# The layer-normed rows are no longer stored: twice x2 comes from the kept xn and a scalar per token

### What is the reference?

```python
h = tok(x)                                   # 4096 x 256
x = layernorm(h)                             # (h - m) / sqrt(v + 1e-5)
xn = rmsnorm(x)                              # eps 1e-6
x2 = x + scan(sigmoid(xn@Wg+bg) * tanh(xn@Wv+bv), 0.001 + 0.998*sigmoid(xn@Wd+bd))
xn2 = rmsnorm(x2)
h3 = h + x2 + (silu(xn2@W_gate) * (xn2@W_up)) @ W_out
y  = h3 + ffn(layernorm(h3))
```

### What does the change do?

The rows x are no longer made. With r = (v + 1e-5)^-0.5 and s = ((1 + 1e-6) v + 1e-11)^-0.5, xn is (h - m) s, so x is xn divided by s/r; the kernel keeps inv = 2 * pin * r * s, with pin = (1 + 1e-6) v + 1e-11, and forms 2 x2 = xn * inv + 2 * scan, where the transposed scan comes out of TensorE doubled already. The RMS epsilon of x2 is multiplied by four, and VectorE makes h + 0.5 * (2 x2). The two powers of the first norm are two instructions of four columns on GpSimd instead of one of eight; the one that xn needs comes first. The third norm writes to xn3 (in the room of x), so its wait, and that of the norm of x2, fall away.

```diff
--- before.py
+++ after.py
@@ -72,14 +72,14 @@
         arena = sb("arena", [P, 18432])
         place = {}
         used = 0
-        for name, size in (("h", 1024), ("x", 1024), ("x2", 1024), ("xn", 1024), ("x3", 512),
+        for name, size in (("h", 1024), ("xn3", 1024), ("x2", 1024), ("xn", 1024), ("x3", 512),
                            ("h3", 2048), ("gvd", 3072), ("seg", 512), ("th", 1024),
                            ("frac", 2048), ("quant", 2048), ("grid", 3072)):
             place[name] = arena[:, used:used + size]
             used += size
         rows = lambda v: v.rearrange("p (t d) -> p t d", d=D)
         h = rows(place["h"])
-        x = rows(place["x"])
+        xn3 = rows(place["xn3"])
         x2 = rows(place["x2"])
         xn = rows(place["xn"])
         x3 = place["x3"]
@@ -136,14 +136,14 @@
         shift = sb("shift", [2 * BITS, 1], I32)
         ones_i = sb("ones_i", [2 * BITS, 1], I32)
         bitmask = sb("bitmask", [2 * BITS, 1], I32)
-        expo = sb("expo", [P, 8])
+        expo = sb("expo", [P, NT])
         quarter = sb("quarter", [P, 1])
         warm = sb("warm", [P, 1])
         st = sb("st", [P, NT, 6])
         mv = sb("mv", [P, NT, 2])
         st3 = sb("st3", [P, NT, 6])
         mv3 = sb("mv3", [P, NT, 2])
-        nmean = sb("nmean", [P, NT])
+        inv = sb("inv", [P, NT])
         pin = sb("pin", [P, 2 * NT])
         scales = sb("scales", [P, 2 * NT])
         ss = sb("ss", [P, NT])
@@ -207,8 +207,8 @@
         carry_rdy = stage("carry_rdy", 1)
 
         sw_lo_rdy = stage("sw_lo_rdy", FS - 1)
-        ln1_step, ln1_rdy, x_rdy, dec_rdy, r2_step, r2_rdy, hx_rdy = (stage(n, k) for n, k in (
-            ("ln1_step", 1), ("ln1_rdy", 1), ("x_rdy", 1), ("dec_rdy", KD), ("r2_step", 1),
+        ln1_step, ln1_rdy, inv_step, inv_rdy, dec_rdy, r2_step, r2_rdy, hx_rdy = (stage(n, k) for n, k in (
+            ("ln1_step", 1), ("ln1_rdy", 2), ("inv_step", 1), ("inv_rdy", 1), ("dec_rdy", KD), ("r2_step", 1),
             ("r2_rdy", 1), ("hx_rdy", 1)))
         ln3_step, ln3_rdy, diff_rdy, ffn_rdy = (stage(n, k) for n, k in (
             ("ln3_step", 1), ("ln3_rdy", 1), ("diff_rdy", FF), ("ffn_rdy", FF)))
@@ -360,25 +360,15 @@
 
                     wait(pool, mv_rdy, i, 1)
                     apart(pool)
-                    nc.gpsimd.tensor_scalar(nmean[:], mv[:, :, 0], -1.0, 0.0, ALU.mult, ALU.add)
                     nc.gpsimd.tensor_scalar(pin[:, 0:NT], mv[:, :, 1], 1.0, LN_EPS, ALU.mult, ALU.add)
                     nc.gpsimd.tensor_scalar(pin[:, NT:], mv[:, :, 1], 1.0 + RMS_EPS, RMS_EPS * LN_EPS, ALU.mult,
                                             ALU.add).then_inc(ln1_step[0], 1)
                     wait(pool, ln1_step, i, 1)
-                    nc.gpsimd.tensor_tensor(scales[:], pin[:], expo[:, 0:2 * NT], ALU.pow).then_inc(ln1_rdy[0], 1)
+                    nc.gpsimd.tensor_tensor(scales[:, NT:], pin[:, NT:], expo[:, 0:NT], ALU.pow).then_inc(ln1_rdy[0], 1)
+                    nc.gpsimd.tensor_tensor(scales[:, 0:NT], pin[:, 0:NT], expo[:, 0:NT], ALU.pow).then_inc(ln1_rdy[0], 1)
                 for f in range(1, FS):
                     if active(first, 1) and f < FS - 1:
                         swiglu_lo(i - 1, f)
-                    if f == FS - 1 and active(first, 0):
-
-                        wait(pool, ln1_rdy, i, 1)
-                        wait(pool, h_rdy, i, 1)
-                        wait(pool, x2_rdy, i, 2, behind=1)
-                        apart(pool)
-                        for t in range(NT):
-                            ins = nc.gpsimd.tensor_scalar(x[:, t], h[:, t], nmean[:, t:t + 1], scales[:, t:t + 1],
-                                                          ALU.add, ALU.mult)
-                        ins.then_inc(x_rdy[0], 1)
                 if active(first, 0):
                     decay(i, 0)
                 if active(first, 1):
@@ -392,12 +382,9 @@
                 if active(first, 0):
                     wait(pool, sq_rdy, i, 1)
                     apart(pool)
-                    nc.gpsimd.tensor_scalar(pin2[:], ss[:], 1.0 / D, RMS_EPS, ALU.mult, ALU.add).then_inc(r2_step[0], 1)
+                    nc.gpsimd.tensor_scalar(pin2[:], ss[:], 1.0 / D, 4 * RMS_EPS, ALU.mult, ALU.add).then_inc(r2_step[0], 1)
                     wait(pool, r2_step, i, 1)
                     nc.gpsimd.tensor_tensor(r2[:], pin2[:], expo[:, 0:NT], ALU.pow).then_inc(r2_rdy[0], 1)
-                if active(first, 0):
-                    wait(pool, xn2_rdy, i, 1)
-                    nc.gpsimd.tensor_tensor(place["x2"], place["x2"], place["h"], ALU.add).then_inc(hx_rdy[0], 1)
                 if first == 0:
 
                     pool.wait_ge(s_whi, 5)
@@ -560,7 +547,7 @@
                     keep_warm(rowb[1], WARM[2], sines3[:, 0])
                 if active(first, 1):
                     wait(pe, xn3_rdy, i - 1, 1)
-                    to_columns(xn, t4_mm)
+                    to_columns(xn3, t4_mm)
                 if first == NCH:
                     down(i, first, 3)
                 elif active(first, 2) and first < NCH:
@@ -877,7 +864,6 @@
                 down_bank = rowb if first == NCH + 1 else [mmb[(FF20 + half) % 4] for half in range(2)]
 
                 def first_stats():
-                    wait(dve, x_rdy, i, 1, behind=1)
                     wait(dve, h_rdy, i, 1)
                     stats(lambda t: h[:, t], st, mv, i, st_rdy, mv_rdy)
 
@@ -890,13 +876,17 @@
                         ins = V.tensor_scalar(xn[:, t], h[:, t], mv[:, t, 0:1], scales[:, NT + t:NT + t + 1],
                                               ALU.subtract, ALU.mult)
                     ins.then_inc(xn_rdy[0], 1)
+                    wait(dve, ln1_rdy, i, 2)
+                    V.scalar_tensor_tensor(out=inv[:], in0=pin[:, NT:], scalar=2.0, in1=scales[:, 0:NT],
+                                           op0=ALU.mult, op1=ALU.mult).then_inc(inv_step[0], 1)
+                    wait(dve, inv_step, i, 1)
+                    V.tensor_tensor(inv[:], inv[:], scales[:, NT:], ALU.mult).then_inc(inv_rdy[0], 1)
 
                 def third_norm(c):
                     wait(dve, ln3_rdy, c, 1)
-                    if active(first, 0):
-                        wait(dve, t1_mm, i, KD)
+                    wait(dve, t4_mm, c, KD, behind=1)
                     for t in range(NT):
-                        ins = V.tensor_scalar(xn[:, t], h3[:, 1 - parity, t], mv3[:, t, 0:1], rstd3[:, t:t + 1],
+                        ins = V.tensor_scalar(xn3[:, t], h3[:, 1 - parity, t], mv3[:, t, 0:1], rstd3[:, t:t + 1],
                                               ALU.subtract, ALU.mult)
                     ins.then_inc(xn3_rdy[0], 1)
 
@@ -972,13 +962,13 @@
                 if active(first, 2):
                     final(i - 2, parity, 0, down_bank[0])
                 if active(first, 0):
+                    wait(dve, inv_rdy, i, 1)
                     for half in range(2):
-                        v = slice(2 * half, 2 * half + 2)
-                        flat = lambda a: a[:, v].rearrange("p t d -> p (t d)")
                         wait(dve, t2_mm, i, half + 1)
-                        wait(dve, x_rdy, i, 1)
-                        V.scalar_tensor_tensor(out=flat(x2), in0=trb[half][:], scalar=0.5, in1=flat(x), op0=ALU.mult,
-                                               op1=ALU.add).then_inc(x2_rdy[0], 1)
+                        for t in (2 * half, 2 * half + 1):
+                            ins = V.scalar_tensor_tensor(out=x2[:, t], in0=xn[:, t], scalar=inv[:, t:t + 1],
+                                                         in1=trb[half][:, t % 2 * D:(t % 2 + 1) * D], op0=ALU.mult, op1=ALU.add)
+                        ins.then_inc(x2_rdy[0], 1)
                 if first == 0:
                     whole_lo(2, st_out, wout, 0.5)
                 if active(first, 1):
@@ -992,8 +982,6 @@
                     interpolate(i - 1, 0)
                 if active(first, 0):
                     wait(dve, r2_rdy, i, 1)
-                    if active(first, 1):
-                        wait(dve, t4_mm, i - 1, KD)
                     for t in range(NT):
                         ins = V.tensor_scalar(xn[:, t], x2[:, t], r2[:, t:t + 1], None, ALU.mult)
                     ins.then_inc(xn2_rdy[0], 1)
@@ -1002,6 +990,8 @@
                         interpolate(i - 1, b)
                     if b == 1 and active(first, 0):
                         lo_parts(i, t3_hi, xta, t3_lo)
+                        V.scalar_tensor_tensor(out=place["x2"], in0=place["x2"], scalar=0.5, in1=place["h"], op0=ALU.mult,
+                                               op1=ALU.add).then_inc(hx_rdy[0], 1)
                 if first == 0:
                     whole_lo(3, st_w1, wf1, QUANT)
```

### What does the profiler show before the change?

One profiled execution on the slowest core, in us unless ns is written; L12 is line 12 of the kernel. 1 busy time (PEld: TensorE's weight loads), 2 busy tenths in 40 slices (PEclk: granted clock), 3 DMA queues, 4 the chain that ended last, 5 costly groups with the idle time before them and its releaser, 6 DMA issues.

```text
span 534.3 us, 8296 instructions
## 1 busy us (share of the span) xinstructions
PE 505.8 (95%) x2728; PEld 424.0 (79%) x2728; DVE 423.1 (79%) x843; ACT 318.4 (60%) x588; POOL 173.4 (32%) x172
## 2 busy tenths in 40 slices
PE   7967999999999999999899999999899999999985
PEld 4335688678998898888798898888798898888974
DVE  6765775579886888769977888779977888789696
ACT  4875433388547673667428674667437764675193
POOL 1041653145324452144324442144324442233000
PEclk8988999999999999999899999999899999999997
DMA  8500000000001000100001000100001000100011
GB/s 262 182 2 0 0 1 0 1 0 2 2 0 41 0 2 2 39 2 0 0 0 40 0 0 1 39 2 0 0 0 40 0 0 1 39 1 0 2 41 39
DMA packets 7869, 10.47 MB, mean 20 GB/s; under 512 B 733, under 2 KB 6942, under 8 KB 7838
## 3 DMA queue, kind: packets, MB, share of 16 engines
q1 hardware_dynamic: 7838, 10.12, 5.8%
HBM read 5.93 MB, written 4.19 MB: 19 GB/s over the span
## 4 chain that ended last, share of the span: by engine, by line
PE 70%; DVE 17%; issue 6%; ACT 4%; POOL 1%; DMA 1%; DVEq 0%; SPq 0%; POOLq 0%; ACTq 0%
PE bank L452 42%; PE bank L486 10%; PE bank L475 10%; PE bank L445 3%; PE bank L432 2%; DVE arena L846 2%; DVE arena L841 2%; DVE arena L909 2%; DVE arena L851 2%; PE bank L581 1%; PE bank L437 1%; DVE wf_lo L819 1%; DVE arena L890 1%; DVE arena L861 1%; DVE bank L857 1%
## 5 line engine op out<-in xcount | busy, mean ns | idle before, releaser
L352 POOL TENSOR_TENSOR sw_lo<-arena,sw_hi 128x512 fp32r<-128x512 f32 x40 | 54.9, 1371 | 107.5 <-ACT sw_hi L702 107.5
L452 PE MATMUL bank<-xt_a_hi,wgu_hi 128*128 128x512 f32 x192 | 76.5, 398 | 1.6 <-DVE arena L909 1.3
L452 PE MATMUL bank<-xt_a_hi,wgu_lo 128*128 128x512 f32 x192 | 75.1, 391 | 0.0
L452 PE MATMUL bank<-xt_a_lo,wgu_hi 128*128 128x512 f32 x192 | 74.8, 389 | 0.0
L745 ACT ACTIVATE arena<-bank,vecs 128x512 int16<-128x512 f32 x64 | 43.6, 685 | 34.9 <-PE bank L452 34.0
L636 ACT ACTIVATE ffn<-arena 128x512 fp32r<-128x512 int16 x64 | 39.2, 625 | 37.4 <-DVE arena L851 37.4
L475 PE MATMUL bank<-wout_hi,sw_hi 128*128 128x256 f32 x192 | 55.6, 290 | 5.0 <-DVE sw_lo L922 3.7
L695 ACT ACTIVATE arena<-bank 128x512 f32<-128x512 f32 x48 | 28.7, 597 | 49.0 <-PE bank L452 41.7
L486 PE MATMUL bank<-wf_hi,ffn 128*128 128x256 f32 x224 | 55.1, 285 | 0.4 <-ACT ffn L636 0.4
L475 PE MATMUL bank<-wout_hi,sw_lo 128*128 128x256 f32 x192 | 55.0, 287 | 0.0
L475 PE MATMUL bank<-wout_lo,sw_hi 128*128 128x256 f32 x192 | 54.8, 286 | 0.0
(11 more groups left out here) (110 smaller groups left out, 1258.7 us busy)
## 6 DMA issues: line engine op xcount, KB each, us to landing
out<-arena SPq DMA_DIRECT2D x7, 512.0 KB, 2.9
arena<-f_w SPq DMA_DIRECT2D x2, 1024.0 KB, 13.0
arena<-w_gu SPq DMA_DIRECT2D x1, 1536.0 KB, 8.2
arena<-w_gvd SPq DMA_DIRECT2D x1, 768.0 KB, 4.8
arena<-w_out SPq DMA_DIRECT2D x1, 768.0 KB, 9.9
out<-arena SPq DMA_DIRECT2D x2, 256.0 KB, 2.1
arena<-ids SPq DMA_DIRECT2D x2, 128.0 KB, 3.4
arena<-w_sine SPq DMA_DIRECT2D x1, 192.0 KB, 3.6
```

Of the source, the lines that this page charges most:

```text
L352: nc.gpsimd.tensor_tensor(sw_lo[:, f % RA], th[:, f % 2], sw_hi[:, f % RA].bitcast(F32), ALU.subtract).then_inc(sw_lo_rdy[0], 1)
L452: mm = pe.matmul(dst, lhs, rhs, start=n == 0, stop=n == len(terms) - 1)
```

### How long did it take before?

| what | value |
|---|---|
| median of three runs | 537.6 us |
| profiled execution | 536.09 us, span 534.3 us |
| TensorE matmul busy | 505.8 us, 95% |
| VectorE, ScalarE, GpSimd busy | 423.1 us (79%), 318.4 us (60%), 173.4 us (32%) |
| granted TensorE clock, mean | 0.971 |
| x2 + h on GpSimd (L400), 128x1024 | 8 times, 33.0 us in all, 4126 ns each |
| rows x on GpSimd (L379), 128x256 | 32 times, 21.0 us in all |
| x2 on VectorE (L980), 128x512 | 16 times, 682 ns each |
| TensorE's longest single waits | 3.0 us for the scan (L960), 2.8 us for xn (L890), both in iteration 0 |
| low part of the FFN's first matrix on VectorE (L819), 128x2048 | 6570 ns, started at 60.27 us |
| wait of gate and up products for L909, once | 1.3 us |

### What was predicted before the run?

TensorE, busy 95% of the span, was taken as the bound. Terms -1.4 + 0.3 + 4.3 - 1.3 + 1.7 = +3.6 us, less about 1 for clock, gave +2.6, 540.2 us; predicted 540.0 us, range 534.8 to 542.2.

### What happened to the run time?

New time over old: 1.0209, so slower.

The changed kernel takes 549.1 us (median of four runs, 547.84 to 549.48), beside 537.7 us for the kernel before on the same chip: a ratio of 1.0209, with a 95% interval of 1.0195 to 1.0224. It is slower, as forecast, but by 11.4 us where 2.4 were forecast, and outside the range.

What follows compares the result with a forecast made beforehand.

Steps and rivals of the forecast that it cites:

- First norm: First norm of chunk 0: without the negated mean and with a shorter power, TensorE's wait of 2.76 us shrinks by about 1.4 us.
- The power of four columns: First norm of chunk 0: a power of four columns, 1.01 us, replaces one of eight, 1.66 us, ahead of xn.
- The negated mean: First norm of chunk 0: this GpSimd instruction of 0.78 us goes, part of the 1.4 us gain.
- A shorter first gap: TensorE's first wait, chunk 0: shortening it may spare some low clock, about 1 us off the sum.
- x2 in four pieces: Making x2 as four instructions costs about 0.3 us back.
- xn2 of chunk 0: Norm of x2, chunk 0: GpSimd's weight subtraction starts first and holds VectorE's xn2, and TensorE with it, about 4.3 us.
- The clock behind that gap: After TensorE's new gap at xn2 of chunk 0, its clock drops again, costing 1.7 us.
- The wait for VectorE's first gate product: After xn2 of chunk 0: VectorE's own weight subtraction is no longer held, giving back the 1.3 us wait for L909.
- That the work which GpSimd loses and VectorE gains lies in slack: Looped iterations: GpSimd's lost 4.1 and 2.6 us and VectorE's added 2 us a chunk do not move the end.
- The way to the other side: Chunk 0: VectorE's first xn2 instruction precedes the subtraction, xn2 is not delayed, about 535.2 us; faster by over 0.3% had 0.30.

### Why was the prediction right about the direction and far off in size?

**The main cause.** The forecast was 540.0 us, 2.4 above the kernel before, and the changed kernel took 549.1. The slowdown of 11.4 us comes from two losses that moving the residual addition from GpSimd to VectorE made: 7.7 us from the scan to h3 of chunk 0, where GpSimd's weight subtraction got ahead of VectorE's xn2, and 4.2 us in the iteration behind the loop, where the addition delayed VectorE. (A gain of 1.9 us from h to the scan, and an h that came 1.9 us later, cancel in the profiles.) With GpSimd's weight subtraction made to wait for xn2 of chunk 0, as it did before, the kernel took 540.1 us instead of 549.1; with the addition also put ahead of the low parts of xn2 in all chunks but the first, where VectorE had stood idle for 1.05 us, it took 534.9 us, which is 0.9963 times its kernel before.

**First norm, said to gain 1.4 us from TensorE's wait for xn: right within 0.2 us, but with its parts mis-sized.** The wait fell from 2.76 to 1.54 us, 1.2 us. The power of four columns took 1.03 us where that of eight took 1.66, as said. The negated mean was said to give 0.78 us and gave 0.3: that was the length of the first GpSimd instruction in the group, and the one that is first now takes 0.78 us as well (from GpSimd's first instruction there to the power went 2.05 us before and 1.78 after). The other 0.3 us was not in the forecast: xn took 1.38 us instead of 1.71, as GpSimd no longer makes the rows x beside it.

**A shorter first gap, said to spare about 1 us of low clock: some 0.6 us, and not each time.** The whole stretch from h to the scan fell by 1.9 us, from 25.59 to 23.67; 1.2 us of that is the wait, and most of the rest is that seven of the steps between the matmuls behind it took 0.43 us, and not nine. The granted clock from 36 to 40 us was 0.81 instead of 0.50. In one profile of the same code it was 0.59 there, and the stretch took 24.74 us.

**x2 in four pieces, said to cost 0.3 us: right.** 1.66 us instead of 1.29.

**xn2 of chunk 0, said to be held for 4.3 us: right, for the reason given.** Without the addition ahead of it, the weight subtraction (4.50 us) started at 56.85 us and VectorE's xn2 at 56.92; xn2 took 5.37 us instead of 1.14. Putting the subtraction ahead of the addition in the kernel before, and nothing else, also gave 5.37 us, and 542.1 us in all. So the direction came out for the reason forecast, though only 0.44 had been given to it. The Trainium skill's page "SBUF — State Buffer", section "Who interferes with whom", states that VectorE's fast tensor_scalar and GpSimd share a pair of ports, that the one that starts first keeps it for its whole instruction and the other blocks; by that rule xn2 waits until the subtraction ends at 61.35 us, and the trace agrees: the first of its four pieces took 4.58 us and ended at 61.50 us, and the other three took 0.8 us together, until 62.29 us.

**The clock behind that gap, said to cost 1.7 us: this step failed, the term was mis-sized.** It cost 4.8 us. The forecast took one stretch of 4 us at a granted clock of 0.58 as the whole price. Here the transposes, the embedding and twelve of the first gate and up matmuls ran at half clock: two windows of 4 us at 0.50, with parts of their neighbours. With the gap filled by five more matmuls of no use, and xn2 exactly as late, the stretch from the scan to h3 of chunk 0 was 4.8 us shorter. The late xn2 cost more through the clock than through the wait, of which 3.7 us were left with the gap filled (40.05 us, beside 36.39 with xn2 on time). The page "TensorE: Matmul & The Clock Gate", Part 1, of the Trainium skill gives only two levels, 1.2 and 2.4 GHz; the trace agrees, since gate matmuls started 0.43 us apart until 72.6 us and 0.23 to 0.25 us apart from then on, and the granted clocks of 0.80 and 0.92 are windows with both.

**The wait for VectorE's first gate product, said to give back 1.3 us: right.** VectorE's own weight subtraction took 2.29 us instead of 6.57, and the wait of 1.3 us is gone.

**That the work which GpSimd loses and VectorE gains lies in slack: this step failed, and it cost 4.2 us that were in no term.** It holds in the loop (376.25 and 375.88 us from h3 of chunk 0 to xn2 of chunk 7). It does not hold in the iteration behind the loop, where VectorE does the last SwiGLU and the GELU of chunk 6 with no pause: it had 0.20 us to spare and was given 1.22 us more. Of that, 0.8 us came through to the first gate product. Then its instructions met GpSimd's low parts at other moments: four were held for 1.0 to 1.1 us each, where two had been, and from VectorE's first gate product to the sixth of that iteration went 19.9 us instead of 18.0. TensorE waited 2.3 us for the high part of the sixth product and did it with clocks of 0.84 and 0.73, where it had 1.00 before, which is 1.4 us more from its low part to h3. Together that is the 4.2 us, within 0.1. With the addition reduced to 4 of 1,024 columns, the stretch from xn2 to h3 of chunk 7 was 31.45 us instead of 35.69 (before: 31.47); with the whole addition put ahead of the low parts, 31.46 us. So one instruction of 1.22 us, put in the wrong place, cost 4.2 us.

**The way to the other side, VectorE's xn2 getting ahead of the subtraction: did not happen** in any profiled execution in which the subtraction stood next in GpSimd's stream (four kernels).

**What stays open.** h of chunk 0 came at 27.2 to 27.6 us in four profiles and at 25.4 to 25.8 us in four others; the changed kernel's was a late one, the kernel before's an early one, 1.9 us of the difference of their spans. The traces show where it arises: the weight loads of the first sine products start 0.85 us apart from 8.15 to 17.82 us in the changed kernel and from about 9.2 to 14.57 us in the kernel before, and 0.43 us apart behind that (the granted clock reads 0.50 there in the one profile, and 1.00 in the other in spite of the same spacing). They do not show why. The two profiles of the old code at this point are early; of the six with the changed code four are late, and the two early ones come from a later session on another chip, so a part of the change in it is not excluded. With the addition left out the median fell by 7.7 us, while the kernel before measured beside it fell by 1.1 and the profiled late stretch explains 4.2; what the rest is stays open. So the sums above rest on the stretches and not on the medians. What share of the 4.2 us belongs to the meetings with GpSimd and what to the clock was read from one trace and not tried apart.

### What carries over to other kernels?

Moving an instruction off an engine changes what stands next in its stream: look at which instruction now starts behind the last signal, and whether it takes the port that the receiver of the signal needs. Don't call an engine's added work slack by the loop alone: look at the iterations ahead of and behind it, where one engine may run with no pause, and put the work where that engine would stand idle anyway, waiting for another. And price a new gap in TensorE's work with the matmuls that follow it at half clock, counted from a trace, as well as with the wait.

### What was not expected of the hardware?

- A gap of 4.8 us in TensorE's work cost another 4.8 us through the clock, with 0.50 granted in two whole windows of 4 us behind it. A gap of 2.3 us near the end was followed by a granted clock of 0.73.
- Here an instruction that stood next in GpSimd's own stream started before the VectorE instruction that was released by the same short one: GpSimd's subtraction started 0.04 us before the end of the power, VectorE's xn2 0.03 us behind it, and in the profiles of all four kernels with that order it was VectorE's that was held.
- Some of VectorE's instructions of 0.29 us and of 0.68 us lost 1.0 to 1.1 us where they met a GpSimd tensor_tensor of 512 columns; one in the kernel before lost 0.2 us (0.85 us at 481.43). With four long meetings in that iteration instead of two, VectorE fell behind by another 1.9 us.
